# Mixture-of-experts layer of a token tower on one core: gates by way of DRAM, earlier preparation of the next group, matmuls as column halves

## The chip, the cores and the metric

One Trainium2 chip, one core of it. The metric is the device time of one execution in microseconds (us), the median of several executions.

## What is computed

Three blocks follow each other on 64 sequences of 200 tokens with 64 features: a token tower (embedding, two layers of Fourier filter and feed-forward), sigmoid attention, and a mixture of eight experts. The change is in the last one:

```python
logits = xt @ Wr + br
probs = jax.nn.softmax(logits, axis=-1)
top_p, top_idx = jax.lax.top_k(probs, 2)
weights = top_p / top_p.sum(axis=-1, keepdims=True)
xn = (xt - mu) * jax.lax.rsqrt(var + LN_EPS)
xe = xn[None, :, :] * ln_g[:, None, :] + ln_b[:, None, :]
h = jax.nn.gelu(jnp.einsum('end,edh->enh', xe, W1) + b1[:, None, :], approximate=False)
y = jnp.einsum('enh,ehd->end', h, W2) + b2[:, None, :]
sel = jnp.take_along_axis(jnp.transpose(y, (1, 0, 2)), top_idx[:, :, None], axis=1)
out = (weights[:, :, None] * sel).sum(axis=1)
```

Every expert is computed for every token, and the gate of a token for an expert outside its two best is zero.

## The kernel before, in words

All activations stay on the chip. 12,800 tokens are 128 tiles of 100 tokens (S = 100); eight tiles are a group, so there are 16 groups (GROUPS), and a group goes through eight experts. The order of the work is written out by hand, once for each engine, in the function `main` of that engine, which walks over the expert slots e = 0 to 7 of group g. Besides the experts of g it carries the preparation of group g + 1, spread over fixed slots. Semaphores tie the engines together; each engine takes its own instructions strictly in order.

In slot e TensorE makes `up` of expert e (lines 1517 and 1518: the 128x128 half of W1, four times with the high and four times with the low f16 part of the input, 400 columns each, into four PSUM banks m_PH), then `down` of the expert before. `down` first broadcasts the gates of that expert over 64 partitions with two matmuls against a selector (m_PW, L1527) and then makes the second product in f32 (m_PY, L1533, eight instructions in the profile for four matmuls). ScalarE turns m_PH into m_G by four Gelu activations (L1475). VectorE copies the gates out of PSUM (m_WBS, L1371), and forms (m_PY + bias) * gates (m_YW, L1376). GpSimd adds m_YW to the sum of the group (m_ACC, L1437). `up` of the next expert waits for the Gelu that frees its bank, `down` waits for the Gelus of its expert and for the m_YW before it, since there is one bank m_PY.

The preparation of group g + 1 before the change:

- slot 0: VectorE `centre` (L711, L713: sums and the centred tiles). Slot 1: ScalarE `square` (L769). Slot 2: VectorE `squares` (L718), then GpSimd `rstd` (L745 to L748, the last a power). Slot 3: VectorE `scale` (m_XN, L722), and TensorE `transpose_in` behind `down`, eight transposes of 128 columns (L785). ScalarE and VectorE then split the result in high and low f16 parts (`high`, L774, and `low`, L729).
- slot 4: TensorE `logits` (L1500, L1501: sixteen matmuls with 100-column weights and 8 moving columns). Slots 4, 5 and 7: VectorE `route` in three parts (L1335 to L1343, L1346 to L1352, L1356 to L1365); between the second and the third GpSimd makes `exponent` (m_EX, L1429).
- slot 0 of group g + 1 itself: TensorE turns the gates (L1509, eight f16 transposes), ScalarE copies them (m_WT, L1467).
- slot 2: TensorE turns the finished sum of group g - 1 back (`transpose_out`, L1540), VectorE adds it to the activations in slot 3 (`finish`, m_OUT, L1386), and the SyncE queue (SP) stores it.

The first group is prepared at the end of the attention part (`expert_transpose` and its companions), and `begin` routes it.

The attention part, which the change leaves as it is but for the first `transpose_in`, has its own helper `halves` (L1108): a matmul with more than 64 weight columns is written as two, one for output partitions 0 to 63 and one for the rest.

## Time and profile before

| | |
|---|---|
| median of 3 runs | 1439.36 us (1437.79 to 1439.61) |
| the profiled execution | 1441.02 us, of which the span from the first to the last instruction is 1439.2 us |
| mixture-of-experts part | about 987 to 1439 us of the span |
| busy share of the span | TensorE matmul 85%, weight load 57%, VectorE 68%, ScalarE 62%, GpSimd 39% |

A busy TensorE is not one at its peak: matmuls are pipelined, a row's duration reaches over the start of the next row, and so the cost of a matmul is the distance from one start to the next. Rows of the timeline merge like neighbours: "x8" is eight instructions. Line numbers are those of the kernel before.

### The profile page before, as it was taken

What the parts mean: (1) busy time and instruction counts of PE and PEld (TensorE: products, weight loads), DVE (VectorE), ACT (ScalarE), POOL (GpSimd) and SP (SyncE); (2) the same over time, 40 slices, a digit from 0 to 9 for tenths busy, and PEclk for the clock granted to TensorE, in tenths of its full rate; (3) what the DMA queues carried; (4) which work ended last, traced back from release to release, by engine and by line L of the source; (5) the groups of instructions that cost most, each with busy time, mean ns of one, the idle gap of its engine ahead of it and who ended that gap; (6) DMA issues with size and microseconds to landing.
All of it is one profiled execution on the core that took longest, in us unless ns stands there. A gap on an engine that the chain in (4) does not pass through costs nothing. (4 is left out here: it accounts for less than half of the span.)

```text
span 1439.2 us, 34416 instructions
## 1 busy us (share of the span) xinstructions
PE 1219.1 (85%) x12899; PEld 813.5 (57%) x12899; DVE 976.9 (68%) x1822; ACT 890.2 (62%) x1534; POOL 564.9 (39%) x612
## 2 busy tenths in 40 slices
PE   0141579977499999999999999998999999999998
PEld 0041554465377777777777777784444444444443
DVE  2358658944566666767777776665777777878784
ACT  2010027712377777777777777775777777777775
POOL 6777017931112222222222222113555555655653
PEclk9955689988699999999999999998999999999999
DMA  4721130021000000000000000000000000000000
GB/s 57 126 64 20 50 94 1 0 66 43 1 2 3 2 0 0 0 0 0 0 0 0 0 0 0 1 3 1 7 7 7 12 6 6 11 6 6 11 6 12
DMA packets 52791, 22.59 MB, mean 16 GB/s; under 512 B 35069, under 2 KB 50851, under 8 KB 52707
## 3 DMA queue, kind: packets, MB, share of 16 engines
q1 hardware_dynamic: 49535, 18.53, 5.7%
q0 software_dynamic: 3200, 3.28, 1.3%
q8 instruction: 38, 0.62, 0.2%
q14 instruction: 18, 0.15, 0.0%
HBM read 18.37 MB, written 3.43 MB: 15 GB/s over the span
## 5 line engine op out<-in xcount | busy, mean ns | idle before, releaser
L1475 ACT ACTIVATE m_G<-m_PH,B1S,SC 128x400 f32<-128x400 f32 x512 | 309.2, 689 | 70.3 <-PE m_PH L1518 70.3
L1061 ACT ACTIVATE a_AT<-a_PS,SC 100x800 f32<-100x800 f32 x256 | 237.2, 927 | 49.5 <-PE a_PS L1108 45.2
L889 DVE TENSOR_TENSOR a_TS<-a_PTT,a_TS 64x400 f16<-64x400 f32 x256 | 146.5, 572 | 86.9 <-ACT a_TS L1040 82.9
L1108 PE MATMUL a_PS<-a_TS,a_H 128*64 128x200 f16 (+1 forms) x2048 | 200.0, 250 | 0.0
L1108 PE MATMUL a_PS<-a_TS,a_L 128*64 128x200 f16 (+1 forms) x2048 | 199.9, 250 | 0.0
L1196 PE MATMUL a_PO<-a_AT,a_U 100*64 100x200 f32 x2048 | 196.3, 332 | 0.0
L1533 PE MATMUL m_PY<-m_G,W2S 128*64 128x400 f32 x1024 | 194.6, 502 | 0.0
L1437 POOL TENSOR_TENSOR m_ACC<-m_ACC,m_YW 128x400 f32<-128x400 f32 x112 | 116.8, 1043 | 141.9 <-DVE m_YW L1376 141.9
L1517 PE MATMUL m_PH<-m_H,W1S 128*128 128x400 f16 x512 | 172.5, 337 | 0.0
L1518 PE MATMUL m_PH<-m_L,W1S 128*128 128x400 f16 x512 | 171.8, 335 | 0.0
L1040 ACT CAST a_TS<-a_PTT 64x400 f16<-64x400 f32 x256 | 123.8, 484 | 65.2 <-PE a_PTT L1108 62.1
L988 POOL TENSOR_TENSOR a_RS<-a_SS,EPS_L 100x4 f32<-100x4 f32 x32 | 6.4, 201 | 383.1 <-DVE a_SS L865 383.1
L1196 PEld LDWEIGHTS a_PO<-a_AT,a_U 100*64 100x64 f32 x2048 | 146.3, 137 | 14.4
L1108 PEld LDWEIGHTS a_PS<-a_TS,a_L 128*64 128x64 f16 (+1 forms) x2048 | 123.0, 104 | 17.4 <-issue 8.9
L881 DVE COPY a_U<-a_PU 100x512 f32<-100x512 f32 x128 | 88.3, 690 | 65.1 <-PE a_PU L1108 63.8
L1108 PEld LDWEIGHTS a_PS<-a_TS,a_H 128*64 128x64 f16 (+1 forms) x2048 | 122.7, 104 | 16.0 <-issue 7.7
L288 POOL DMA_INDIRECT Z<-in_L_tok_item_emb_dram,IDX x100 | 107.2, 1072 | 33.8 <-issue 30.2
L1376 DVE SCALAR_TENSOR_TENSOR m_YW<-m_PY,B2S,m_WBS 128x400 f32<-128x400 f32 x128 | 81.1, 634 | 54.1 <-PE m_PY L1533 48.5
L1533 PEld LDWEIGHTS m_PY<-m_G,W2S 128*64 128x64 f32 x1024 | 72.2, 137 | 54.2 <-issue 50.5
L1371 DVE COPY m_WBS<-m_PW 128x400 f32<-128x400 f32 x128 | 73.1, 571 | 30.3 <-PE m_PW L1527 25.4
L1517 PEld LDWEIGHTS m_PH<-m_H,W1S 128*128 128x128 f16 x512 | 50.4, 99 | 70.3 <-ACT m_G L1475 42.1
L622 ACT ACTIVATE f_SQ<-f_CEN 100x512 f32<-100x512 f32 x36 | 21.2, 622 | 89.9 <-DVE f_CEN L561 89.9
(227 smaller groups left out, 2308.9 us busy)
## 6 DMA issues: line engine op xcount, KB each, us to landing
T<-kernels_dram SPq DMA_DIRECT2D x32, 312.5 KB
out_dram<-m_OUT SPq DMA_DIRECT2D x16, 200.0 KB
Z<-in_L_tok_item_emb_dram,IDX POOLq DMA_INDIRECT x100, 3.3
W1N<-in_L_ffn_W_dram SPq DMA_DIRECT2D x2, 512.0 KB
POS<-in_L_tok_pos_emb_dram SPq DMA_DIRECT2D x2, 350.0 KB
W1R<-in_L_ffn_W_dram SPq DMA_DIRECT2D x1, 512.0 KB
W2S<-in_L_ffn_W_dram SPq DMA_DIRECT2D x1, 512.0 KB
D1Z<-in_L_tok_d_w_dram SPq DMA_DIRECT2D x2, 128.0 KB
```

Of the source, the lines that this page charges most:

```text
L288: nc.gpsimd.indirect_dma_start(Z[:, t, :], None, emb, bass.IndirectOffsetOnAxis(ap=IDX[:, t:t + 1], axis=0)).then_inc(sem(f"gathered{t // ...
L881: nc.vector.tensor_copy(U[b][:, i, :, :].rearrange("s h d -> s (h d)"), PU[0:S, :]).then_inc(sem("a_u_sb"), 1)
L889: nc.vector.tensor_tensor(ts[other, h % 2, :], PTT[own, 0:NC], ts[own, h % 2, :], ALU.subtract).then_inc(sem("a_tlow"), 1)
L1040: nc.scalar.copy(TS[h // 2 % 2][own, h % 2, :], PTT[own, 0:NC]).then_inc(sem("a_tcast"), 1)
L1061: nc.scalar.activation(AT[k][:], PS[k % 2][0:S, :, 0:NC], ACT.Tanh, scale=SC[0:S, 0:1]).then_inc(sem("a_tanh"), 1)
L1108: last = nc.tensor.matmul(out[lo:hi], w[:, lo:hi], x, **flags)
L1196: last = nc.tensor.matmul(PO[bb * HID:(bb + 1) * HID, 0:SEQ], U[b][:, 2 * bb + jc, h, :], AT[h % 4][:, bb, jc * SEQ:(jc + 1) * SEQ], start ...
L1437: nc.gpsimd.tensor_tensor(ACC[b][:], ACC[b][:], YW[e % 2][:], ALU.add).then_inc(sem("m_acc"), 1)
L1475: nc.scalar.activation(G[e % 2][:, k, c, :], PH[i][:, 0:NC], ACT.Gelu, bias=B1S[:, e, c:c + 1], scale=SC[:, 2:3]).then_inc(sem("m_gelu"), 1)
L1517: nc.tensor.matmul(PH[i][:, 0:NC], w, EH2[b][:, k, :], start=True, stop=False)
L1518: nc.tensor.matmul(PH[i][:, 0:NC], w, EL2[b][:, k, :], start=False, stop=True).then_inc(sem("m_h"), 1)
L1533: last = nc.tensor.matmul(PY[k * HID:(k + 1) * HID, 0:NC], W2S[:, e, c, :], G[e % 2][:, k, c, :], start=(c == 0), stop=(c == 1))
```

## The change

The gates no longer go through f16 high and low parts, a selector matmul and a PSUM copy for each expert. One f32 matmul turns the gates of a whole group to rows (`turn_gates`), VectorE copies them to SBUF (`gates_out`), the SP queue stores them in DRAM and reads them back in eight DMAs (four pairs of experts by two halves of 64 partitions), each broadcast over 64 partitions, into m_WBS, which now holds all eight experts of a group. m_PY has two banks. The preparation of group g + 1 is moved: `centre`, `square`, `squares` and `rstd` to slots 5, 6, 7 and 7 of the group before g, `scale` and `transpose_in` to slot 0, `logits` to slot 1, `route` to slots 1, 2 and 3, `exponent` to slot 2, the turn of the gates to slot 4. Matmuls with more than 64 weight columns are written as two column halves, and the transposes `transpose_in` and `transpose_out` become matmuls with the identity, in halves too. The loops are unrolled differently (`in_order`). The load of the selector goes away.

```diff
+        def column_halves(out, w, x, m, **flags):
+            for lo in range(0, m, HID):
+                hi = min(lo + HID, m)
+                last = nc.tensor.matmul(out[lo:hi], w[:, lo:hi], x, **flags)
+            return last
         def expert_norm_tensor(pe, PT):
             def transpose_in(g, b):
                 pe.wait_ge(sem("m_norm"), g + 1)
-                if not first(g):
-                    pe.wait_ge(sem("m_wt"), g)
...
-                    last = nc.tensor.transpose(PT[t // 4][:, (t % 4) * S:(t % 4 + 1) * S],
-                                               EXN[b][:, t, :, :], EYE[0:S, 0:S])
+                    last = column_halves(PT[t // 4][:, (t % 4) * S:(t % 4 + 1) * S],
+                                         EXN[b][:, t, :, :].rearrange("s d h -> s (d h)"), EYE[0:S, 0:S], P,
+                                         start=True, stop=True)
...
+            def in_order(eng, begin, main):
+                begin()
+                for g in range(4):
+                    main(g, g % 2)
+                with eng.Fori(2, GROUPS // 2 - 1) as i:
+                    for b in range(2):
+                        main(2 * i + b, b)
+                for g in range(GROUPS - 2, GROUPS):
+                    main(g, g % 2)
             @block.sync
...
+                def gates(g):
+                    flat = turn_dram[g].rearrange("s h -> (s h)")
+                    by_token = flat.rearrange("(n s) -> n s", s=S)
+                    by_expert = flat.rearrange("(e k c) -> e k c", e=EXPERTS, k=2)
+                    sp.wait_ge(sem("m_wt"), g + 1)
+                    sp.dma_start(by_token, WT[:]).then_inc(sem("m_gates_stored"), 16)
+                    sp.wait_ge(sem("m_gates_stored"), 16 * (g + 1))
+                    for j in range(EXPERTS // 2):
+                        pair = slice(2 * j, 2 * j + 2)
+                        if g > 0:
+                            sp.wait_ge(sem("m_yw"), EXPERTS * (g - 1) + 2 * j + 2)
+                        for k in range(2):
+                            sp.dma_start(WBS[k * HID:(k + 1) * HID, pair, :],
+                                         by_expert[pair, k, :].partition_broadcast(HID)
+                                         ).then_inc(sem(f"m_gates_loaded{j}"), 16)
+                for g in range(GROUPS):
+                    if g >= 2:
+                        store(g - 2)
+                    gates(g)
...
-                        link(v.tensor_tensor(WG[:], OH1[:], OH2[:], ALU.add))
                         if not first(g):
                             dve.wait_ge(sem("m_wt_ps"), g)
-                        link(v.tensor_copy(WP[:, :, 0:EXPERTS], WG[:]))
-                        v.tensor_tensor(WP[:, :, HID:HID + EXPERTS], WG[:], WP[:, :, 0:EXPERTS],
-                                        ALU.subtract).then_inc(sem("m_wp"), 1)
-                def weigh(n, e):
-                    dve.wait_ge(sem("m_w"), n + 1)
-                    nc.vector.tensor_copy(WBS[e % 2][:], PW[:, 0:NC]).then_inc(sem("m_wbs"), 1)
-                    dve.wait_ge(sem("m_wbs"), n + 1)
+                        v.tensor_tensor(WG[:].rearrange("s (e t) -> s t e", t=GT), OH1[:], OH2[:],
+                                        ALU.add).then_inc(sem("m_wg"), 1)
+                def gates_out(g):
+                    dve.wait_ge(sem("m_wt_ps"), g + 1)
+                    if not first(g):
+                        dve.wait_ge(sem("m_gates_stored"), g * 16)
+                    nc.vector.tensor_copy(WT[:], PWT).then_inc(sem("m_wt"), 1)
+                def weigh(n, e, g):
+                    dve.wait_ge(sem(f"m_gates_loaded{e // 2}"), (g + 1) * 32)
                     dve.wait_ge(sem("m_y"), n + 1)
...
+                def begin():
+                    route(0, 0, 0)
+                    route(0, 0, 1)
+                    centre(1, 1)
+                    route(0, 0, 2)
+                    squares(1, 1)
...
+                def begin():
+                    square(1, 1)
...
-                        nc.tensor.matmul(o, EH2[b][:, t // 4, cols], WRS[:], start=True, stop=False)
-                        last = nc.tensor.matmul(o, EL2[b][:, t // 4, cols], WRS[:], start=False, stop=True)
+                        column_halves(o, EH2[b][:, t // 4, cols], WRS[:], S, start=True, stop=False)
+                        last = column_halves(o, EL2[b][:, t // 4, cols], WRS[:], S, start=False, stop=True)
...
+                def turn_gates(g):
+                    pe.wait_ge(sem("m_wg"), g + 1)
+                    nc.tensor.matmul(PWT, WG[:], EYE[0:S, 0:S], start=True, stop=True).then_inc(sem("m_wt_ps"), 1)
...
-                    nc.tensor.matmul(PH[i][:, 0:NC], w, EH2[b][:, k, :], start=True, stop=False)
-                    nc.tensor.matmul(PH[i][:, 0:NC], w, EL2[b][:, k, :], start=False, stop=True).then_inc(sem("m_h"), 1)
+                    column_halves(PH[i][:, 0:NC], w, EH2[b][:, k, :], P, start=True, stop=False)
+                    column_halves(PH[i][:, 0:NC], w, EL2[b][:, k, :], P, start=False, stop=True).then_inc(sem("m_h"), 1)
+                def down(n, e):
+                    if late(n):
+                        pe.wait_ge(sem("m_yw"), n - 1)
...
                 def main(g, b):
                     nxt, nb = g + 1, 1 - b
                     for e in range(EXPERTS):
                         n = g * EXPERTS + e
                         for i in range(4):
                             up(n, e, b, i)
                         if e > 0:
+                            down(n - 1, e - 1)
...
                         if e == 2 and exists(g - 1):
+                            if exists(nxt):
+                                pe.wait_ge(sem("m_l2"), 2 * nxt + 2)
                             transpose_out(g - 1, nb)
                         if exists(nxt):
-                            if e == 3:
+                            if e == 0:
                                 transpose_in(nxt, nb)
+                            if e == 1:
+                                logits(nxt, nb)
+                            if e == 1 and first(g):
+                                turn_gates(0)
                             if e == 4:
-                                logits(nxt, nb)
+                                turn_gates(nxt)
```

## Rows read from the trace of the kernel before

**Rows 1.** Busy time in a stretch; columns: stretch, us, PE, PEld, DVE, ACT, POOL, TensorE clock

```profile
1030.00:1424.00 394.00, 391.75 (x2592) 181.48 (x2591) 305.93 (x637) 305.45 (x519) 216.99 (x242) 1.00 0.04 8
```

**Rows 2.** Timeline of TensorE, one expert slot: start, duration, what

```profile
1237.19 0.34 PE L1517 MATMUL m_PH<-m_H,W1S 128*128 128x400 f16 x1
...
1238.65 0.36 PE L1527 MATMUL m_PW<-m_WT,SEL 128*64 128x400 f16 x2
1238.84 1.51 PE L1533 MATMUL m_PY<-m_G,W2S 128*64 128x400 f32 x8
1240.28 0.34 PE L1517 MATMUL m_PH<-m_H,W1S 128*128 128x400 f16 x1
```

**Rows 3.** Timeline of TensorE, what a group has besides its slots

```profile
1250.09 0.64 PE L1540 MATMUL m_PT<-EYE,m_ACC 128*100 128x128 f32 x4
...
1253.85 0.91 PE L785 MATMUL m_PT<-EYE,m_XN 100*128 100x100 f32 x8
...
1257.67 0.21 PE L1500 MATMUL m_PT<-WRS,m_H 128*100 128x8 f16 x1
1258.44 0.33 PE L1517 MATMUL m_PH<-m_H,W1S 128*128 128x400 f16 x1
```

**Rows 4.** Timeline of TensorE in the attention part, matmuls already written as halves

```profile
699.80 0.91 PE L1108 MATMUL a_PU<-EYE,a_XN 100*64 100x100 f32 x16
...
703.02 0.34 PE L1108 MATMUL a_PTT<-a_H,AS 128*64 128x400 f16 x2
703.19 0.34 PE L1108 MATMUL a_PTT<-a_L,AS 128*64 128x400 f16 x2
...
985.12 0.65 PE L1108 MATMUL a_PU<-EYE,a_RO 128*64 128x128 f32 x8 [0.62 <-ACT a_RO L1069]
```

**Rows 5.** Timeline of ScalarE, VectorE, GpSimd: the preparation behind `transpose_in`

```profile
1247.12 0.65 ACT L769 ACTIVATE m_SQ<-m_CEN 100x512 f32<-100x512 f32 x1
...
1248.05 0.67 DVE L718 TENSOR_REDUCE m_SS<-m_SQ 100x8 f32<-100x512 f32 x1
...
1249.22 0.20 POOL L745 TENSOR_TENSOR m_RV<-m_SS,EPS_L 100x8 f32<-100x8 f32 x1
...
1250.06 1.65 POOL L748 TENSOR_TENSOR m_RS<-m_VR,NHALF 100x8 f32<-100x8 f32 x1
...
1250.26 0.63 DVE L1376 SCALAR_TENSOR_TENSOR m_YW<-m_PY,B2S,m_WBS 128x400 f32<-128x400 f32 x1 [0.83 <-PE m_PY L1533]
...
1251.11 2.41 ACT L1475 ACTIVATE m_G<-m_PH,B1S,SC 128x400 f32<-128x400 f32 x4 [1.04 <-PE m_PH L1518]
...
1251.68 1.03 POOL L1437 TENSOR_TENSOR m_ACC<-m_ACC,m_YW 128x400 f32<-128x400 f32 x1
...
1251.74 2.05 DVE L722 TENSOR_TENSOR m_XN<-m_CEN,m_RS 100x1024 f32<-100x1024 f32 x1
```

**Rows 6.** Timeline of VectorE and GpSimd: parts two and three of the routing

```profile
1234.83 0.22 DVE L1346 SCALAR_TENSOR_TENSOR m_LOG<-m_OH,m_LOG 100x64 f32<-100x64 f32 x1
...
1237.15 1.65 POOL L1429 TENSOR_TENSOR m_EX<-m_E,m_DF 100x8 f32<-100x8 f32 x1 [1.13 <-DVE m_DF L1352]
...
1241.01 0.16 DVE L1356 TENSOR_SCALAR m_WA<-m_EX 100x8 f32<-100x8 f32 x1
...
1242.78 0.22 DVE L1361 TENSOR_TENSOR m_WG<-m_OH 100x64 f32<-100x64 f32 x1
```

**Rows 7.** Start of the part and TensorE's slot 5 of the first and last group

```profile
992.41 1.64 POOL L1429 TENSOR_TENSOR m_EX<-m_E,m_DF 100x8 f32<-100x8 f32 x1 [8.99 <-DVE m_DF L1352]
...
1012.72 0.33 PE L1517 MATMUL m_PH<-m_H,W1S 128*128 128x400 f16 x1
...
1420.71 0.34 PE L1517 MATMUL m_PH<-m_H,W1S 128*128 128x400 f16 x1
```

**Rows 8.** Busy time and TensorE clock at the start (columns as in rows 1)

```profile
996.00:1000.00 4.00, 2.99 (x16) 1.41 (x18) 1.82 (x3) 3.19 (x6) 0.00 (x0) 0.54 0.00 0
```

**Rows 9.** Waits of the SP queue: for whom, total us, times, longest

```profile
SPq L1305 <- DMA out_dram<-m_OUT: 2.5, 1, 2.5
```

More of the change, by code:

```diff
@@ L241, in _ @@
                         (IOTA[:], iota8.partition_broadcast(S)),
-                        (SEL[:], selector),
                         (LASTW[:], iln_w[1, :].partition_broadcast(S)),
@@ L1287, in build @@
             PT = [pb(st, f"m_PT{i}", [P, 512]) for i in range(2)]
-            PL = PT[0]
+            PL = PT[1]
+            PWT = PT[1][0:EXPERTS * GT, NC:NC + S]
             PH = [pb(st, f"m_PH{i}", [P, 512]) for i in range(4)]
-            PY = pb(st, "m_PY", [P, 512])
-            PW = pb(st, "m_PW", [P, 512])
-            PW16 = PT[1][:, 0:NC].bitcast(F16)
+            PY = [pb(st, f"m_PY{i}", [P, 512]) for i in range(2)]
             out_v = out.rearrange("b (u s) h -> s (b u) h", u=2)
@@ L1297, in exists, with store @@
                 return not isinstance(g, int) or 0 <= g < GROUPS
+            def in_order(eng, begin, main):
[7 more added lines that the diff above has]
+                    main(g, g % 2)
             @block.sync
             def _(sp):
-                for g in range(GROUPS):
+                def store(g):
@@ L1304, in _ @@
+                for g in range(GROUPS):
+                    if g >= 2:
+                        store(g - 2)
+                    gates(g)
+                for g in range(GROUPS - 2, GROUPS):
+                    store(g)
                 for b in range(2):
                     sp.wait_ge(sem(f"m_stored{b}"), 16 * (GROUPS // 2))
-            NR = 20
+            NR = 18
             @block.vector
             def _(dve):
-                nc.vector.memset(WP[:], 0.0).then_inc(sem("m_init"), 1)
@@ L1437, in accumulate @@
                         nc.gpsimd.tensor_tensor(ACC[b][:], ACC[b][:], YW[e % 2][:], ALU.add).then_inc(sem("m_acc"), 1)
-                def begin(g, b):
-                    if first(g):
-                        exponent(0, 0)
+                def begin():
+                    exponent(0, 0)
+                    rstd(1, 1)
                 def main(g, b):
@@ L1447, in main @@
                         if exists(nxt):
-                            if e == 2:
-                                rstd(nxt, nb)
-                            if e == 3:
+                            if e == 0:
                                 logit_scale(nxt, nb)
-                            if e == 6:
-                                exponent(nxt, nb)
+                        if exists(g + 2) and e == 7:
+                            rstd(g + 2, b)
                         if e > 0:
@@ L1516, in up @@
                     w = W1S[:, e, c * P:(c + 1) * P]
-                    nc.tensor.matmul(PH[i][:, 0:NC], w, EH2[b][:, k, :], start=True, stop=False)
-                    nc.tensor.matmul(PH[i][:, 0:NC], w, EL2[b][:, k, :], start=False, stop=True).then_inc(sem("m_h"), 1)
-                def down(n, e, b, group):
-                    if not first(n):
-                        pe.wait_ge(sem("m_wbs"), n)
-                        pe.wait_ge(sem("m_yw"), n)
-                    if e == 0:
-                        pe.wait_ge(sem("m_wt"), group + 1)
-                    for k in range(2):
-                        last = nc.tensor.matmul(PW[k * HID:(k + 1) * HID, 0:NC], SEL[:, e, :], WT[b][:, k, :],
-                                                start=True, stop=True)
-                    last.then_inc(sem("m_w"), 1)
+                    column_halves(PH[i][:, 0:NC], w, EH2[b][:, k, :], P, start=True, stop=False)
[3 more added lines that the diff above has]
+                        pe.wait_ge(sem("m_yw"), n - 1)
                     pe.wait_ge(sem("m_gelu"), 4 * n + 4)
@@ L1539, in transpose_out, with begin @@
                     for p in range(GT // 2):
-                        last = nc.tensor.transpose(PT[0][0:S, p * P:(p + 1) * P], ACC[b][:, p * S:(p + 1) * S], EYE[:])
+                        last = column_halves(PT[0][:, p * P:(p + 1) * P], ACC[b][:, p * S:(p + 1) * S], EYE[:], S,
+                                             start=True, stop=True)
                     last.then_inc(sem("m_ot"), 1)
-                def begin(g, b):
-                    if first(g):
-                        logits(0, 0)
+                def begin():
+                    logits(0, 0)
                 def main(g, b):
```

97 lines of the change are left out of this document (38 added, 59 removed).

## The prediction

> **What bounds the kernel now.** I first read the busy time of the middle of the expert part: TensorE is busy for 391.75 of 394 us at the full clock, the other engines for 305 or less [rows 1]. So a microsecond taken from TensorE's own queue counts, unless an input is late there. Next the timeline of one slot: `up` starts at 1237.19, the gate broadcast 1.46 later, `m_PY` 0.19 after that, and the next `up` 1.44 later: 3.09 us a slot, with no wait [rows 2]. In `up` a matmul of 400 columns can be told to cost 0.17: the halves in attention start 703.19 - 703.02 = 0.17 apart, as a pair [rows 4]. Eight make 1.35, not 1.46. The eight m_PY rows are four pairs and last 1.51 with a tail of about 0.17 [rows 2], so a pair takes 0.336 and all of them 1.345, not 1.44. The missing 0.1 on either side is the passage between weights of 128 columns and of 64; it is absent in attention, where all are halves.
>
> The rest of a group is the eight gate transposes, the outward transposes (0.64 by their row), the inward ones (0.91), and the logits, 1258.44 - 1257.67 = 0.77 [rows 3]. What one of them costs is its row less the tail of about 0.17 that lies under the next: 0.48 and 0.74. From slot 5 of group 0 to slot 5 of group 15 are 1420.71 - 1012.72 = 407.99 us [rows 7], 27.2 a group.
>
> **The slot after.** The two broadcasts go (0.19), both passages go (about 0.2), and nothing is added: 8 x 0.168 + 4 x 0.336 = 2.69, a gain of 0.40 a slot or 3.2 a group. ScalarE needs 2.41 for the four Gelus [rows 5], so it doesn't bind; VectorE loses the PSUM copy.
>
> **A rule against it.** Would halves cost more than one wide matmul? The pair of 400 columns in attention is 0.17 apart, like a wide one [rows 4]. The Trainium skill speaks against the change here: in "TensorE: Matmul & The Clock Gate", Weight-path perf modes, only a full 128-column weight in a type other than f32 gets the fast load, and in "TensorEngine Tiling (Array Packing)", Restrictions, column tiling switches it off. By that rule the loads of the halves might come to the surface and a slot would not reach 2.69; by the rows they stay hidden at 400 columns, and for the 8-column logits no row here shows it. I take the rows.
>
> **The other pieces of a group.**
> - `transpose_in`: eight f32 tiles of 100 moving columns. As halves, attention's four tiles make sixteen instructions in eight pairs and last 0.91 [rows 4], as long as the eight single transposes of now [rows 3]: a pair costs what a transpose cost, 0.086, and a tile needs two pairs, as an f32 product is two passes. Sixteen pairs: 1.37, up from 0.74.
> - `transpose_out`: four tiles, eight pairs. Four pairs last 0.65 [rows 4], as four transposes do now (0.64) [rows 3]: 0.109 each, 0.87 in all, up from 0.48.
> - Turn of the gates: one f32 matmul, two passes of 100 columns at 0.086: 0.17.
> - `logits`: sixteen pairs for sixteen matmuls. No row shows halves with 8 moving columns. Lower bound 0.45, if a pair gets cheaper with the width of its weights (64 for 100 columns of 0.77/16 = 0.048); upper bound 1.5, if both halves are paid in turn. I take 0.75, the present cost, since pairs elsewhere cost what one did.
>
> Sum without waits: 8 x 2.69 + 1.37 + 0.87 + 0.17 + 0.75 = 24.7.
>
> **Waits that take their place.** The preparation is moved, but the distance from `square` to `transpose_in` stays two slots, and these get 0.8 shorter; the outward transposes no longer lie between. Count from the start of `up` in slot 6. Gelus start 0.54 later (1251.11 [rows 5] against 1250.09 + 0.48 = 1250.57 [rows 3]) and free ScalarE at 2.83; `square` 0.65: 3.48. The m_YW of slot 5 can start 1.61 after its `down` (1250.26 [rows 5] against 1250.09 - 1.44 [rows 2, 3]), at 2.96, and takes 0.63; VectorE's sums 0.67 behind it: 4.23. GpSimd has the 1.03 of m_ACC for that m_YW until 4.69; from L745 to the end of L748 are 2.49 (1249.22 to 1251.71) [rows 5]: 7.18. m_XN 2.05, and TensorE starts 2.11 after it (1251.74 to 1253.85) [rows 3, 5]: 9.32. TensorE itself would be ready after three slots, at 8.07. So it waits 1.25 in every group, where now the chain ends within 0.2 of `down`: 1253.85 against 1250.57 + 3.09 = 1253.66 [rows 2, 3].
>
> Then the routing. Count from the start of `up` in slot 1. Slot 2 begins at 3.44, slot 3 at 7.0 (outward transposes), slot 4 at 9.7; TensorE reaches the turn of the gates at 12.4. VectorE: m_YW of expert 1 at 6.4; part two of `route` 6.95 to 9.2 (2.25, to just before 1237.15); `exponent` 1.65: 10.9; part three to WG 2.0 (1241.01 to 1243.0) [rows 6]: 12.95. A wait of 0.6. Both waits are behind each other on TensorE, and `up` of the next slot is queued behind them; who waits for that is ScalarE, which has slack.
>
> A group then takes 24.7 + 1.25 + 0.6 = 26.55, against 27.2.
>
> The gates' way through DRAM: the copy to rows is done at about 14, and they are first needed near 29 of the same count. A store of 200 KB landed 2.5 after its wait began [rows 9]; a store and a load are 5 to 6, so 9 us are to spare. On SP the store of the output queues behind the last pair of loads, which waits for expert 7; the output buffer is wanted two groups later, so this costs nothing. If the cover were gone, each us would count in full.
>
> **Start.** Here the change loses. TensorE now needs group 1 normalised before `up` of expert 1. `exponent` starts at 992.4 now [rows 7], about 0.3 sooner with two setup instructions gone, ends near 993.8; route part three 1.4, sums 0.67, rstd 2.5, m_XN 1.2 to 2.05 (shorter with GpSimd idle): `transpose_in` at 999.8. Meanwhile TensorE has idled ten us. After a shorter idle it shows 0.54 of its clock [rows 8], half speed, 1.2 GHz, so I take 2.7 for these: 1002.5. Expert 1, `down` 0, logits and the turn: 1006.5. Then store, load and their issues, 5.5: first m_YW at 1012. From there VectorE is the chain: m_YW 0.6, route one 2.3, m_YW 0.6, route two 2.2, exponent 1.7, route three 2.1, turn: 1022. Half clock after this second idle, about 2. Attention's end is 0.5 longer (its own `transpose_in`). Slot 5 of group 0 starts at 1024.7, against 1012.7: a loss of 12, uncertain by 4 either way. The dropped selector load lies under the gathers: nothing.
>
> **End.** Group 14 to 15 prepares nothing: 8 x 2.69 + 0.87 = 22.4. Behind slot 5 of group 15 three slots gain 1.2, the wait for the single m_PY 0.8 more, and the outward turn loses 0.4: 1.6 gained.
>
> **Sum.** 14 x 26.55 + 22.4 = 394.1 against 407.99: -13.9. With +12.0 and -1.6: -3.5 on the profiled execution, whose 1441.02 stands 1.7 above the median of the runs. Taken off the median: **1435.9 us**, 0.24% faster. What a measurement can tell from no change is about 0.2%, 2.9 us.
>
> **Rivals.**
> - *All of TensorE's gain comes through*: m_XN wins its race against m_ACC, `exponent` is early, and both waits vanish: 14 x 1.85 = 26 less, 1410. For it: m_XN lost that race by 0.06 only (1251.68, 1251.74 [rows 5]). Against: the slots get shorter and no link of the chain does.
> - *Logits paid twice* (the slower side): the loads of the 64- and 36-column halves follow each other, with 8 columns to hide them; a pair costs 0.094, not 0.047. 16 x 0.047 x 15 = 11.3 more: 1447. It decides from 0.074 a pair on, where the 3.5 turn into +2.9. The fast-load rule of the skill bears on this too. Against it: pairs of 100 f32 columns show no such cost.
> - *The first trip through DRAM is slow*: the eight loads share the queue, and the first pair lands after 10 us, not 5.5; all of VectorE's chain slips: 1440.5, no change. For it: nothing in the trace reads one row 64 times.
> - *The change doesn't do what it says*: halves run one after the other, a slot gains 2.7. Rows 4 exclude it nearly.
>
> **How the numbers follow.** The forecast has 0.50, by itself 1428 to 1443 (start by 4, waits by 0.3 a group each way). Full gain 0.14, logits twice 0.22, slow trip 0.11, the last 0.03. The range takes in all but the full gain and the last case: 1424 to 1449. Faster: 0.28 of the forecast, 0.14, and 0.02 of the slow trip, 0.44. Within 0.2%: 0.16, 0.01 and 0.06, 0.23. Slower: 0.06 of the forecast, 0.21, 0.03 and 0.03, 0.33.
>
> **What would show it.** Slots of 2.69 from `up` to `up`; idle of TensorE ahead of `transpose_in` near 1.2 and ahead of the turn of the gates near 0.6 in every group; `transpose_in` 1.37, `transpose_out` 0.87, logits 0.75 long; slot 5 of group 0 near 1024.7. I am wrong if slots stay above 2.8, if the idle ahead of `transpose_in` is under 0.5, or if the first m_YW comes well before or after 1012.

## The result, and the profile after

The changed kernel takes 1441.48 us (median of 20 runs, 1439.05 to 1444.37); the kernel before, run on the same chip, takes 1439.39 (20 runs, 1437.45 to 1441.88). The ratio is 1.0015, with a 95% interval from 1.0009 to 1.0021: slower by 0.15%, where the forecast was 0.24% faster. The profiled execution took 1440.26 us, of which the span is 1438.3. So a large change moved almost nothing, and the question is where TensorE's gain went.

The busy time of the same 394 us as before, to be read against [rows 1] (columns as there):

```profile
1030.00:1424.00 394.00, 366.25 (x4001) 283.93 (x3998) 246.50 (x508) 301.50 (x515) 219.54 (x242) 1.00 0.26 70
```

TensorE is busy for 366.25 of 394 us, not 391.75. The work left it and idle time came in its place. The timeline of TensorE in one group shows where: `down` in slot 0, `transpose_in` behind it, slot 1 with the logits, slot 2 with `transpose_out`, slot 3, and the turn of the gates at the end of slot 4.

```profile
1220.06 1.60 PE L1557 MATMUL m_PY<-m_G,W2S 128*64 128x400 f32 x8
1222.75 1.59 PE L779 MATMUL m_PT<-EYE,m_XN 100*64 100x100 f32 x32 [1.09 <-DVE m_XN L720]
1224.17 0.34 PE L779 MATMUL m_PH<-m_H,W1S 128*64 128x400 f16 x2
...
1225.52 1.52 PE L1557 MATMUL m_PY<-m_G,W2S 128*64 128x400 f32 x8
1226.87 0.18 PE L779 MATMUL m_PT<-WRS,m_H 128*64 128x8 f16 x2
...
1227.29 0.35 PE L779 MATMUL m_PH<-m_H,W1S 128*64 128x400 f16 x1
...
1230.00 1.10 PE L779 MATMUL m_PT<-EYE,m_ACC 128*36 128x128 f32 x16
1230.88 0.40 PE L779 MATMUL m_PH<-m_H,W1S 128*64 128x400 f16 x2
...
1233.57 0.40 PE L779 MATMUL m_PH<-m_H,W1S 128*64 128x400 f16 x2
...
1234.92 1.57 PE L1557 MATMUL m_PY<-m_G,W2S 128*64 128x400 f32 x8
1237.35 0.30 PE L1541 MATMUL m_PT<-EYE,m_WG 100*64 100x100 f32 x1 [0.85 <-DVE m_WG L1396]
```

`up` and `down` now take 1.35 each, a slot 2.70 (1233.57 - 1230.88 = 2.69 is one; before it was 3.09 [rows 2]). The pieces cost 1224.17 - 1222.75 = 1.42, 1227.29 - 1226.87 = 0.42 and 1230.88 - 1230.00 = 0.88. A `down` costs 1.345, so TensorE was ready for `transpose_in` at 1221.40 and started 1.35 later, and ready for the turn at 1236.27 and started 1.08 later.

The engines that TensorE waits for, on either side of these two waits (VectorE, then GpSimd):

```profile
1220.57 2.05 DVE L720 TENSOR_TENSOR m_XN<-m_CEN,m_RS 100x1024 f32<-100x1024 f32 x1 [0.91 <-POOL m_RS L746]
...
1227.97 1.03 DVE L1370 TENSOR_TENSOR m_LOG<-m_LOG,BR 100x64 f32<-100x64 f32 x1
...
1230.48 0.63 DVE L1411 SCALAR_TENSOR_TENSOR m_YW<-m_PY,B2S,m_WBS 128x400 f32<-128x400 f32 x1 [0.19 <-DVE m_OH L1376]
...
1235.04 1.00 DVE L1389 TENSOR_SCALAR m_WA<-m_EX 100x8 f32<-100x8 f32 x1 [0.44 <-POOL m_EX L1469]
...
1237.02 0.27 DVE L1396 TENSOR_TENSOR m_WG<-m_OH 100x64 f32<-100x64 f32 x1
```

```profile
1220.50 1.04 POOL L1477 TENSOR_TENSOR m_ACC<-m_ACC,m_YW 128x400 f32<-128x400 f32 x1
...
1233.36 1.65 POOL L1469 TENSOR_TENSOR m_EX<-m_E,m_DF 100x8 f32<-100x8 f32 x1 [1.14 <-DVE m_DF L1385]
1234.97 1.04 POOL L1477 TENSOR_TENSOR m_ACC<-m_ACC,m_YW 128x400 f32<-128x400 f32 x1
```

m_WA works on 100 x 8 values and took 0.16 before [rows 6]. Here it takes 1.00 and ends (1236.04) as m_ACC does (1236.01). m_XN (2.05) starts 0.07 behind an m_ACC too. In the kernel before it was m_WB that met an m_ACC in this part of the routing (its lines view, 1080 to 1400 us; columns: busy, mean ns of one, idle before):

```profile
L1337 DVE TENSOR_TENSOR m_LOG<-m_LOG,BR 100x64 f32<-100x64 f32 x12 | 9.6, 800 | 0.4
L1358 DVE TENSOR_TENSOR m_WB<-m_EX,m_WA 100x8 f32<-100x8 f32 x11 | 8.7, 788 | 0.4
```

Slot 5 starts at 1020.21 in group 0, at 1048.74 in group 1, at 1398.64 in group 14 and at 1421.12 in group 15:

```profile
1020.21 0.36 PE L779 MATMUL m_PH<-m_H,W1S 128*64 128x400 f16 x1
...
1048.74 0.36 PE L779 MATMUL m_PH<-m_H,W1S 128*64 128x400 f16 x1
...
1398.64 0.36 PE L779 MATMUL m_PH<-m_H,W1S 128*64 128x400 f16 x1
...
1421.12 0.33 PE L779 MATMUL m_PH<-m_H,W1S 128*64 128x400 f16 x1
```

From group 0 to 15 these are 400.91 us (407.99 before [rows 7]): 7.1 won. The 13 groups in the middle take 349.90, 26.92 each. They took 27.31 each before (slot 5 starts at 1039.95 in group 1 and at 1394.98 in group 14), so a middle group gained only 0.4, and 13 of them 5.1. The last interval, in which nothing is prepared, gained 3.2, and the first lost 1.3.

The start, VectorE and SP, then TensorE:

```profile
991.66 0.28 DVE L1396 TENSOR_TENSOR m_WG<-m_OH 100x64 f32<-100x64 f32 x1
...
995.07 1.22 DVE L720 TENSOR_TENSOR m_XN<-m_CEN,m_RS 100x1024 f32<-100x1024 f32 x1 [2.59 <-POOL m_RS L746]
...
1003.63 0.25 DVE L1403 COPY m_WT<-m_PT 64x100 f32<-64x100 f32 x1 [2.72 <-PE m_PT L1541]
1010.18 0.63 DVE L1411 SCALAR_TENSOR_TENSOR m_YW<-m_PY,B2S,m_WBS 128x400 f32<-128x400 f32 x1 [6.30 <-DMA m_WBS<-turn_dram]
```

```profile
984.06 0.20 PE L779 MATMUL m_PT<-WRS,m_H 128*64 128x8 f16 x2 [1.76 <-PEq L799]
...
996.35 2.94 PE L779 MATMUL m_PT<-EYE,m_XN 100*64 100x100 f32 x32 [8.73 <-DVE m_XN L720]
...
1010.87 2.61 PE L1557 MATMUL m_PY<-m_G,W2S 128*64 128x400 f32 x8 [3.22 <-DVE m_YW L1411]
...
1020.20 0.30 PE L1541 MATMUL m_PT<-EYE,m_WG 100*64 100x100 f32 x1 [3.38 <-DVE m_WG L1396]
```

From the first logits to slot 5 of group 0 are 36.15 us; before they were 1012.72 [rows 7] less 987.54 (its first logits), 25.18. So 11.0 are lost at the start, 7.1 won in the groups and 1.3 at the end (from slot 5 of group 15 to the end of the span 17.2 against 18.5): the expert part is 2.6 longer. Ahead of it the profiled execution of after happens to be 3.5 shorter (984.06 against 987.54). In the profiles of the other runs the first logits start between 985.4 and 988.5, whatever the kernel, so this is not a gain of the change.

### The profile page after: what moved, and what is told of

It is laid out like the page before. It is cut to its first block and busy times, and to the rows that moved or that the text cites. A ratio compares the mean times of both kernels' runs of the same rounds, so it can differ in the third digit from the quotient of the medians.

```text
span 1438.3 us, 37163 instructions
## 1 busy us (share of the span) xinstructions
PE 1183.8 (82%) x14403; PEld 921.8 (64%) x14403; DVE 908.2 (63%) x1676; ACT 879.6 (61%) x1518; POOL 566.4 (39%) x612
## 3 DMA queue, kind: packets, MB, share of 16 engines
q1 hardware_dynamic: 69103, 45.04, 12.4%
HBM read 44.46 MB, written 3.84 MB: 34 GB/s over the span
## 5 line engine op out<-in xcount | busy, mean ns | idle before, releaser
L1557 PE MATMUL m_PY<-m_G,W2S 128*64 128x400 f32 x1024 | 207.7, 504 | 3.5 <-DVE m_YW L1411 3.2
L779 PE MATMUL m_PH<-m_H,W1S 128*64 128x400 f16 x1024 | 188.4, 337 | 0.0
L779 PE MATMUL m_PH<-m_L,W1S 128*64 128x400 f16 x1024 | 187.4, 336 | 0.0
L1557 PEld LDWEIGHTS m_PY<-m_G,W2S 128*64 128x64 f32 x1024 | 106.3, 138 | 37.1 <-issue 8.0
L779 PEld LDWEIGHTS m_PH<-m_L,W1S 128*64 128x64 f16 x1024 | 97.8, 111 | 15.4 <-issue 2.7
L779 PEld LDWEIGHTS m_PH<-m_H,W1S 128*64 128x64 f16 x1024 | 97.0, 111 | 14.1 <-issue 0.8
```

The lines of the kernel that those rows point to most:

```text
L779: last = nc.tensor.matmul(out[lo:hi], w[:, lo:hi], x, **flags)
L1557: last = nc.tensor.matmul(PY[e % 2][k * HID:(k + 1) * HID, 0:NC], W2S[:, e, c, :], G[e % 2][:, k, c, :], start=(c == 0), stop=(c == 1))
```

## The experiments

Each run stands beside runs of the kernel before, whose median moved a little (1440.09, 1438.49 and 1440.08 us in the three sets). What a run wins against the changed kernel is therefore worked out from the ratios: its ratio to the kernel before, less the 1.0015 of the change, times 1439.4 us.

**Preparation one slot sooner.** In the changed kernel `centre`, `square`, `squares` and `rstd` move from slots 5, 6, 7, 7 to 4, 5, 6, 6.

```diff
-                        if exists(g + 2) and e == 7:
+                        if exists(g + 2) and e == 6:
                             squares(g + 2, b)
```

> The changed kernel with one edit: centre, square, squares and rstd of group g + 2 each one expert slot sooner (4, 5, 6, 6 for 5, 6, 7, 7). Theory (the serial chain over four engines ends 1.35 us after TensorE wants to start transpose_in, once in a group): the wait ahead of transpose_in goes, 14 x 1.35 = 19 us less than the changed kernel, some 1422 us. Rival (TensorE isn't what the group waits for: what this wait gives back another takes, the one ahead of the turn of the gates above all): no change, and that wait grows from 1.1 towards 2.4 us.

1423.37 us, ratio 0.9881 (0.9865 to 0.9896): 19 us less than the change. The lines view of this kernel (1080 to 1360 us; columns: busy, mean ns of one, idle before):

```profile
L779 PE MATMUL m_PT<-EYE,m_XN 100*64 100x100 f32 x352 | 18.2, 249 | 0.0
L720 DVE TENSOR_TENSOR m_XN<-m_CEN,m_RS 100x1024 f32<-100x1024 f32 x11 | 13.4, 1218 | 0.0
...
L1541 PE MATMUL m_PT<-EYE,m_WG 100*64 100x100 f32 x22 | 4.2, 275 | 10.5 <-DVE m_WG L1396 10.5
```

No idle time is left ahead of `transpose_in`. m_XN no longer meets m_ACC and takes 1.218 us, not 2.05. The wait ahead of the gates stays, 0.95 in each of eleven groups (this view counts from the end of the row before, and so shows less than the 1.08 between starts). From one `transpose_in` to the next a middle group takes 25.67 us, not 26.92: of the 1.35 that TensorE had waited, 1.25 came through. Up to the second `transpose_in` another 3.1 were won: the 1.35 ahead of it, and 1.7 in slots 5 and 6 of group 0, which ran at the full clock here (2.72 and 2.69 from `up` to `up`, granted clock 1.00) and partly at half clock in the profile of the change (4.13 and 2.98, granted clock 0.66 in slot 5). TensorE idles 3.38 us ahead of slot 5 in both profiles, so that idle time alone does not decide the clock, and whether the move had a part in keeping it is open.

**Turn of the gates one slot later** (`turn_gates` and `gates_out` in slot 5, not 4).

```diff
-                            if e == 4:
+                            if e == 5:
                                 turn_gates(nxt)
```

> The changed kernel with one edit: the turn of the gates and their copy in expert slot 5 for 4. Theory (the routing chain on VectorE and GpSimd ends 1.1 us after TensorE wants the gates, and a slot of 2.7 us is more than that): the wait goes, 15 x 1.1 = 16 us less than the changed kernel, some 1425 us; the gates are then in DRAM 2.7 us later, with about 9 us to spare. Rival (the trip through DRAM is nearly late already): VectorE waits for the loaded gates, and the gain is half or less.

1422.2 us, ratio 0.9876 (0.9861 to 0.9891): 20 less than the change. The same view:

```profile
L779 PE MATMUL m_PT<-EYE,m_XN 100*64 100x100 f32 x352 | 17.5, 252 | 11.5 <-DVE m_XN L720 11.5
...
L1541 PE MATMUL m_PT<-EYE,m_WG 100*64 100x100 f32 x22 | 3.7, 249 | 0.0
```

The second wait is gone, the first is as it was. A middle group takes 25.76 us, 1.16 less than in the change, and up to the second `transpose_in` another 4.0 were won. That no later wait takes its place also says that the gates' trip through DRAM had more than a slot to spare.

**Both together.**

> The changed kernel with both moves together: centre, square, squares and rstd one slot sooner, and the turn of the gates one slot later. Theory (the two waits of a group are separate, each is paid in full, and behind both lies nothing but TensorE's own work): TensorE's work of a group is 8 x 2.70 + 1.42 + 0.89 + 0.20 + 0.42 = 24.5 us; the period goes from 26.9 to 24.5 and the time to about 1405 (1441.5 less 15 x 2.4 = 36). Rival A (another engine binds behind TensorE, VectorE or GpSimd, which has the whole preparation in fewer slots): the period stays above 25.2 and the time above 1414. Rival B (the two moves disturb one another, as both put work into slots 4 to 6): one wait comes back, 1418 or more.

1406.42 us, ratio 0.9779 (0.9762 to 0.9795). Its busy time (columns as in rows 1):

```profile
1030.00:1370.00 340.00, 340.00 (x3814) 278.31 (x3812) 226.77 (x500) 284.32 (x486) 208.85 (x234) 1.00 0.31 76
```

This is 34 less than the change. TensorE is busy all the time. A group takes 24.51 us in the timeline, which is the sum of its pieces: 8 x 2.70 + 1.42 + 0.88 + 0.20 + 0.42 = 24.5. In the groups the two waits are separate and add: 1.25 and 1.16 a group alone, 2.41 together. At the start they do not: up to the second `transpose_in` the two moves win 3.1 and 4.0 us alone and 4.5 together. All three profiles have the full clock from slot 5 of group 0 on, so each count holds the same 1.7 us of clock, which can be won only once. So 2.6 of the difference between 34 and 19 + 20 lie at the start.

**Expert 2's sum cut to eight columns**, in the changed kernel. The other 392 columns of one expert are missing from the output.

```diff
+                        m = 8 if e == 2 else NC
-                        nc.gpsimd.tensor_tensor(ACC[b][:], ACC[b][:], YW[e % 2][:], ALU.add).then_inc(sem("m_acc"), 1)
+                        nc.gpsimd.tensor_tensor(ACC[b][:, 0:m], ACC[b][:, 0:m], YW[e % 2][:, 0:m],
+                                                ALU.add).then_inc(sem("m_acc"), 1)
```

> The changed kernel, in which GpSimd adds only 8 of the 400 columns of expert 2's m_YW to the sum of the group (the other columns of that expert are missing from the output); all else is as it was. In the changed kernel the addition of expert 2 runs from 1234.97 to 1236.01, and m_WA on VectorE, 0.16 us in the kernel before, runs from 1235.04 to 1236.04. Theory (VectorE's instruction cannot proceed while GpSimd's runs, and this is what makes the wait ahead of the turn of the gates 1.08 and not 0.6 or less): m_WA takes under 0.3, m_WG comes 0.8 sooner, TensorE waits 0.3 ahead of the turn, and the time falls by 15 x 0.8 = 12 us to about 1429. Rival (m_WA is late for another reason, as a slower read of m_EX just written): m_WA stays at 1.00 and the time moves by less than 2.

1429.63 us, ratio 0.9927 (0.991 to 0.9944): 13 less. VectorE and GpSimd:

```profile
1230.13 0.17 DVE L1389 TENSOR_SCALAR m_WA<-m_EX 100x8 f32<-100x8 f32 x1 [0.44 <-POOL m_EX L1469]
```

```profile
1228.44 1.65 POOL L1469 TENSOR_TENSOR m_EX<-m_E,m_DF 100x8 f32<-100x8 f32 x1 [1.14 <-DVE m_DF L1385]
1230.06 0.20 POOL L1478 TENSOR_TENSOR m_ACC<-m_ACC,m_YW 128x8 f32<-128x8 f32 x1
```

m_WA has the same input at the same distance (0.44 behind m_EX) and takes 0.17 as soon as GpSimd is done at once. So its 1.00 was time in which it stood while GpSimd's addition ran. TensorE, ready for the turn at 1231.35 in this kernel (`down` at 1230.00 and 1.345), started it at 1231.62: 0.27 later, not 1.08. So 0.81 of that wait hung on the addition, and a middle group takes 26.09 us, 0.83 less.

**Group 1 prepared three slots later within group 0**, its own slots shifted, and the gates of group 0 turned before the first second product.

```diff
+                        off = 3 if first(g) else 0
                         if exists(nxt):
-                            if e == 0:
+                            if e == off:
                                 scale(nxt, nb)
...
+                        if e == 1 and first(g):
+                            turn_gates(0)
                         if e > 0:
```

> The changed kernel with group 1 prepared within group 0 three slots later, as in the kernel before (square in slot 1, squares and rstd 2, scale and transpose_in 3, logits 4, routing 4 to 6, turn of the gates 7), and the gates of group 0 turned before the first second product. Groups 1 to 15 as in the changed kernel. Theory (the start loses 11 us to the chain ahead of the first transpose_in and to the trip through DRAM, and about 1.7 more to half clock after the second idle stretch): 10 to 13 us less than the changed kernel, some 1430 us, 0.6 per cent under the kernel before. Rival (the trip through DRAM and VectorE's chain set the start alone): 3 us or less.

1438.21 us, ratio 0.9982 (0.9973 to 0.9992): 5 less, where 10 to 13 were expected, so the theory missed. TensorE's waits in this kernel:

```profile
995.34 0.30 PE L1548 MATMUL m_PT<-EYE,m_WG 100*64 100x100 f32 x1 [2.94 <-DVE m_WG L1396]
...
1004.00 2.50 PE L1564 MATMUL m_PY<-m_G,W2S 128*64 128x400 f32 x8 [2.87 <-DVE m_YW L1411]
...
1009.62 2.93 PE L779 MATMUL m_PT<-EYE,m_XN 100*64 100x100 f32 x32 [3.13 <-DVE m_XN L720]
```

The copy of the gates came 7 us sooner (996.48), but now nothing lay between it and the first m_YW (1003.31, 6.8 later), and `squares` of group 1, queued behind that m_YW on VectorE, waited for the DRAM trip too. The experiment moved two things, and one took back a part of what the other gave.

**Only the gates of group 0 sooner**: turned and copied before `transpose_in` of group 1, all else as in the change.

```diff
+                        if e == 0 and first(g):
+                            turn_gates(0)
                         if exists(nxt):
                             if e == 0:
                                 transpose_in(nxt, nb)
                             if e == 1:
                                 logits(nxt, nb)
-                            if e == 1 and first(g):
-                                turn_gates(0)
```

> The changed kernel, with the gates of group 0 turned and copied before transpose_in of group 1, not behind the logits of group 1; nothing else. In the changed kernel m_WG of group 0 is there at 991.9, the copy m_WT is made at 1003.6 and the first m_YW comes 6.5 us after it, at 1010.2, while the second product of expert 0 is ready at 1003. Theory (the way through DRAM stands on the critical path at the start, and only there): the store leaves near 993, the loads have landed by 999, the first m_YW comes at 1003, and the kernel gets 6 to 7 us shorter, about 1435. Rival (the start is set by the chain of VectorE and GpSimd that prepares group 1 and routes it, and the trip runs beside it): the first m_YW comes at 1003, but the time moves by less than 2.

1434.07 us, ratio 0.9969 (0.9958 to 0.998): 7 less. The timeline has m_WT at 994.96 and the first m_YW at 1005.59, behind m_PY and no longer behind a DMA:

```profile
994.96 0.25 DVE L1403 COPY m_WT<-m_PT 64x100 f32<-64x100 f32 x1
...
1005.59 0.63 DVE L1411 SCALAR_TENSOR_TENSOR m_YW<-m_PY,B2S,m_WBS 128x400 f32<-128x400 f32 x1 [2.33 <-PE m_PY L1557]
```

From the first logits (986.53) to slot 5 of group 0 (1015.71) are 29.2 us, 7.0 less than in the change. So 7 of the 11 us lost at the start were the wait for the gates' trip, and its cause the place of the turn, which came 11 us after m_WG was there (991.94 in the change), not the trip's length. Slots 5 and 6 of group 0 ran at the full clock here too, 1.7 us on top in this profile; the medians show 7 in all.

**The clock kept**: 44 matmuls of 400 columns, then 58, whose result nobody reads, while TensorE waits for the first `transpose_in`.

```diff
+                        if e == 0 and first(g):
+                            for r in range(44):
+                                nc.tensor.matmul(PY[1][:, 0:NC], W1S[:, 0, 0:P], EH2[0][:, 0, :],
+                                                 start=True, stop=True)
```

> The changed kernel, with 44 matmuls of 400 columns more, whose result nobody reads, into the idle bank m_PY, while TensorE waits for the first transpose_in of the expert part (8.7 us idle, behind which the granted clock is at its half level, 1.2 GHz, from 990.8 to 1000.8). They are added work and change no output. Theory (the half clock at the start costs what the rows at both levels differ by: transpose_in 2.94 against 1.42, the first up 0.33 against 0.17 a pair): the clock stays at 2.4 GHz up to transpose_in, the copy of the gates comes 2.5 us sooner, and the time is 2 to 3 us shorter, near 1439. Rival (the later idle stretches, from 1007.5 and from 1016.8, set the start, and what is won is waited out there): under 1 us. In neither case does the loss at the start, 11 us, go by more than a quarter.

With 44: 1440.53 us, ratio 1.0007 (0.9997 to 1.0016), about 1 less than the change, with intervals that overlap. The clock was full through the added matmuls, but they ended 2.4 us before `transpose_in` could start, and it ran at half clock all the same (2.94 us, granted clock 0.51). So this run did not make its condition. The clock came back sooner behind it, in the middle of the next `up`: m_WT came 18.6 after the first logits and not 19.6, and as the trip to the first m_YW took 6.55 again, slot 5 of group 0 came 1.0 sooner too (35.2 for 36.15).

> As the kernel with 44 added matmuls whose result nobody reads, now with 58, so that they end about when m_XN is there; with 44 TensorE was idle for 2.4 us behind them and transpose_in still ran at 1.2 GHz (2.94 us). Theory (with no idle time the clock stays at 2.4 GHz, and the half clock at the start is worth what the rows differ by): transpose_in 1.42, m_WT 2.5 us sooner than in the changed kernel counted from the first logits, the time 2 to 3 us shorter than the changed kernel, near 1439. Rival (the later idle stretches of group 0, 3.2 and 3.4 us, take back what is won): m_WT is sooner by that much, but slot 5 of group 0 by less than 1.

With 58: 1441.01 us, ratio 1.0009 (0.9999 to 1.0018), not to be told from the change and under the 2 to 3 us that were expected. TensorE:

```profile
986.58 0.18 PE L779 MATMUL m_PT<-WRS,m_H 128*64 128x8 f16 x2 [1.76 <-PEq L799]
...
990.13 9.99 PE L1587 MATMUL m_PY<-m_H,W1S 128*128 128x400 f16 x58
1000.05 1.59 PE L779 MATMUL m_PT<-EYE,m_XN 100*64 100x100 f32 x32
...
1022.63 0.30 PE L1541 MATMUL m_PT<-EYE,m_WG 100*64 100x100 f32 x1 [3.37 <-DVE m_WG L1396]
1022.64 0.36 PE L779 MATMUL m_PH<-m_H,W1S 128*64 128x400 f16 x1
...
1025.37 0.33 PE L779 MATMUL m_PH<-m_H,W1S 128*64 128x400 f16 x1
```

`transpose_in` now ran at 2.4 GHz (1.59 where it was 2.94), though 1.2 later, counted from the first logits, than in the change (13.5 against 12.3), since the added matmuls were still running when m_XN was done (998.72). m_WT (1005.08) came 18.5 after the first logits and not 19.6: 1.1 sooner, where the full clock would have given about 2.4 without that delay. Then the trip to the first m_YW (1012.63) took 7.55 us, where it took 6.55 in the change, and slot 5 of group 0 came 36.1 after the first logits, as before. Slot 5 itself lasted 2.73 us (1022.64 to 1025.37) and not 4.13, at the full clock behind 3.37 us of idle time. But the kernel with the preparation one slot sooner, which has no added matmuls, kept its clock there too, behind 3.38. So this is not to be credited to the added matmuls. The two runs win about 1 us each by the medians, which the intervals do not tell from nothing. Neither had the full clock at the first `transpose_in` without a delay, so what the half clock costs there stays open: up to 2.4 by the rows, little next to the 11 us of the start.

**True transposes**, on the kernel with both waits moved away: `transpose_in` and `transpose_out` as they were before the change.

```diff
-                    last = column_halves(PT[t // 4][:, (t % 4) * S:(t % 4 + 1) * S],
-                                         EXN[b][:, t, :, :].rearrange("s d h -> s (d h)"), EYE[0:S, 0:S], P,
-                                         start=True, stop=True)
+                    last = nc.tensor.transpose(PT[t // 4][:, (t % 4) * S:(t % 4 + 1) * S],
+                                               EXN[b][:, t, :, :], EYE[0:S, 0:S])
```

> As the kernel with both waits moved away, with transpose_in and transpose_out as they were before the change: eight and four true transposes of 128 and 100 weight columns, not matmuls with the identity in halves. Theory (an f32 matmul is two passes, a transpose one, and with the waits gone TensorE's own work binds): 0.68 and 0.41 less a group, given back in part by four passages between 128 and 64 weight columns of 0.1 each: 0.7 less a group, 10 us in all against the kernel with both waits moved away, near 1395. Rival (behind the moves another engine or a wait binds): under 3 us less. Second rival (the passage costs more at small tiles than at 400 columns): 0 to 5 less.

1395.71 us, ratio 0.9705 (0.9689 to 0.9721): 11 less than the kernel with both waits moved away (0.9779), as expected. A middle group takes 23.92 us, not 24.51. So the matmul form, with its double number of pairs, costs 0.6 a group where nothing waits. What it cost in the changed kernel, with the waits in place, no run tests.

**All moves together**, with the gates of group 0 turned sooner, and then the same with the logits wide.

> All that helped in one kernel: the preparation one slot sooner, the turn of the gates one slot later, true transposes, and the gates of group 0 turned before transpose_in of group 1. Theory (the terms add, as each stands on TensorE's path at a place of its own): 1395.7 of the kernel without the last of these, less the 4 to 7 us that the earlier turn of group 0 was worth, and a few more if the half clock of slots 4 to 7 of group 0 (2 us in all) goes with the idle time: 1386 to 1391. Rival (in group 0 the turn of the gates of group 1 and VectorE's chain behind it now bind, as the turn stands in slot 5): under 3 us less, 1393 or more.

1389.3 us, ratio 0.9647 (0.9631 to 0.9663), 3.5% faster than before the change, and 8 us less than the kernel before it in this list, from which only the sooner turn of group 0 tells it apart. TensorE is busy throughout (columns as in rows 1):

```profile
1030.00:1360.00 330.00, 330.00 (x3266) 210.13 (x3263) 224.31 (x496) 282.69 (x483) 206.11 (x229) 1.00 0.31 78
```

> As the kernel with all moves, but the logits written as before the change, sixteen matmuls with 100 weight columns, not thirty-two with 64 and 36. Theory (halves of 8 moving columns are the cheaper form: a pair of them starts 0.027 after the one before, the wide one 0.047 to 0.048): 0.33 more a group, up to 0.2 more for two passages between weights of 100 and 64 columns: 5 to 8 us slower than the kernel with all moves. Rival (the loads of the halves are paid in turn and lie elsewhere, as in a longer start of the next up): as fast or faster than the kernel with all moves.

1395.9 us, ratio 0.9693 (0.9677 to 0.9709): 6.6 more. The logits of this kernel:

```profile
1052.88 1.51 PE L1556 MATMUL m_PY<-m_G,W2S 128*64 128x400 f32 x8
1054.32 0.21 PE L1534 MATMUL m_PT<-WRS,m_H 128*100 128x8 f16 x1
...
1055.15 0.36 PE L779 MATMUL m_PH<-m_H,W1S 128*64 128x400 f16 x2
```

Wide, they take 0.83 from their first start to the next `up`, in halves 0.42 (above), and `down` ahead of them costs 1.44, not 1.345: the passage is paid.

**Only `up` as halves**, in the kernel before; nothing else of the change.

```diff
-                    nc.tensor.matmul(PH[i][:, 0:NC], w, EH2[b][:, k, :], start=True, stop=False)
+                    column_halves(PH[i][:, 0:NC], w, EH2[b][:, k, :], P, start=True, stop=False)
```

> The kernel before with one edit: the first product (up) written as column halves, nothing else. Theory (0.09 us is lost at each passage between 128-column and 64-column weights): the slot falls from 3.09 to 2.91 us, in four of eight slots by 0.09 only since the wide transposes and logits then have passages of their own; about 17 us less TensorE time, of which a new wait ahead of transpose_in takes back 5, so 1427 us. Rival (the 0.09 belong to the change from f16 to f32 or to the waits ahead of the products, not to the width): the slot stays at 3.09, no change. Second rival (the loads of 64-column weights are slower and show): slower.

1434.39 us, ratio 0.9964 (0.9951 to 0.9978): 5 less than before, where 13 were expected. A slot without other pieces fell from 3.09 to 2.87 (from one broadcast of gates to the next, in the timeline: 1204.10 - 1201.24 = 2.86), about as the passages say (2.91 was expected). The slots with pieces did not: their wide pieces still have passages around them, and the one with the turn of the gates grew from 3.63 to 3.84. The lines view (1080 to 1400 us):

```profile
L792 PE MATMUL m_PT<-EYE,m_XN 100*128 100x100 f32 x96 | 10.9, 256 | 2.4 <-DVE m_XN L722 1.6
...
L1516 PE MATMUL m_PT<-m_EYE,m_WP 100*128 100x100 f16 x88 | 5.8, 209 | 3.6 <-DVE m_WP L1372 3.6
```

Ahead of `transpose_in` TensorE idles for 2.4 us in these twelve groups (0.7 in the kernel before), ahead of the turn for 3.6 (1.2), now behind VectorE: waits at the same two places as in the change, at a smaller size. They begin as soon as a slot gets shorter.

## Why the prediction was wrong

The sum failed at the term "a group then takes 26.55"; it takes 26.92 in the 13 middle groups. Point by point:

- **The slot**: 2.69 forecast, 2.70 measured, and passages as halves remove them, shown by `up` alone. By the Trainium skill, "TensorE: Matmul & The Clock Gate", Weight-path perf modes, the fast load is lost with a part of the columns. The trace agrees: one load of 128 columns took 99 ns on the mean in the kernel before (L1517), one of 64 columns 111 now (L779). But it does not come to the surface at 400 columns, as a pair still costs 0.17.
- **The pieces**: `transpose_in` 1.42 (1.37), `transpose_out` 0.88 (0.87), turn 0.2 (0.17): right. The logits took 0.42, below the lower bound 0.45 and far from the 0.75 taken. The sum without waits, 24.7, is 24.5 in the kernel that has none.
- **The wait ahead of `transpose_in`**: 1.25 forecast, 1.35 measured. The chain of the working had a slip that hardly moves it: ScalarE is free at 0.54 + 2.41 = 2.95, not 2.83, which puts VectorE's sums at 4.27 and not 4.23.
- **The wait ahead of the turn of the gates**: 0.6 forecast, 1.08 measured. This is the step that failed: the term was put at half its size. By the rows it has three parts. TensorE reached it at 1236.27, 12.1 after slot 1 began and not 12.4, since the logits were 0.33 cheaper. That did not help VectorE, because part one of `route` (with m_LOG at 1.03) now held m_YW of expert 1 (the 0.19 ahead of 1230.48). And part three ended at 13.1, not 12.95: m_WA stood for 0.84 while m_ACC ran, where in the 2.0 taken from the kernel before m_WB had stood for 0.6. With GpSimd's addition out of the way the wait was 0.27 (the run with expert 2's sum cut). So nearly all that the cheaper logits saved turned into waiting, which is read from the rows and was not tried by itself, and both waits together are 2.43 a group, not 1.85. Against the forecast a group is 26.92 - 26.55 = 0.37 longer, or, unrounded, 5.1 us over 14 groups.
- **The start**: counted from the first logits, slot 5 of group 0 came 11.0 later (11.5 forecast), the first m_YW at 26.1 (24.5). From there to slot 5 the chain took 10.0, as the sum had it from 1012 to 1022. The 2 that the sum added for half clock ahead of slot 5 did not come there. They came behind it, in slots 5 and 6 of group 0 (4.13 and 2.98 from `up` to `up`, 2.70 otherwise): 1.7 us behind the point up to which the start was summed, and only in some of the profiles. That the start came out within 0.5 of the forecast is therefore luck in part: 1.6 too late up to the first m_YW and 2 too much behind it cancel. The sum had the gates' trip on the path, rightly; it did not ask whether a different order would hide it, which is worth 7 us.
- **The end**: last interval 22.48 (22.4), 1.3 gained behind it (1.6).

Together: 5.1 + 1.7 = 6.8 too little won in the groups, less 0.5 too much charged at the start, and 0.3 at the end: the expert part came out 2.6 longer, not 4.0 shorter. The miss is 5.6 us, or 0.4% of the time. The measured 1441.48 lies within the range, but the change made the kernel slower and not faster.

Of the rivals, *all of the gain comes through* is what the kernel with both moves does: 1406, where the rival said 1410. *Logits paid twice* is excluded: halves are the cheaper form. *The first trip is slow*: 6.55 us from the copy to the first m_YW, not 5.5, but not ten for a load either. *The change doesn't do what it says* is excluded by the slot.

So a gain of some 2.8 a middle group was there from the start (27.3 to 24.5), and the order of the work took back 2.4 of it as two waits, and 11 us once, at the start. Two moves of one slot give the first back, one move of the first turn gives 7 of the 11.

## What to carry to other kernels

When the bound engine gets faster, write its slots down again together with the chain of every other engine: a piece prepared "two slots ahead" is prepared less time ahead when slots shrink, and a chain that just kept up becomes a wait. A term of the bound engine that turns out cheaper can be worth nothing while a wait stands behind it, if the chain that is waited for does not get shorter with it; so compare forms of a matmul once more when the waits are gone. An order that is right in the steady state should be read again for the first group, where the idle engine may be free to start the long trip at once.

## What the hardware showed that was not expected

- A small VectorE instruction stands while a GpSimd addition of 128 x 400 f32 runs: m_WA (100 x 8) 1.00 us against 0.17, m_LOG (100 x 64) 1.03 against 0.23 at the start, where GpSimd has nothing to add; the large m_XN 2.05 against 1.22. Where the addition was cut to 0.20 us, m_WA took 0.17. Not every instruction stands: a reduction of the routing (m_M, 1231.28, 0.22 us) ran at its usual length inside an m_ACC (1231.19 to 1232.22), and the m_EQ behind it (1231.53, tensor against tensor) took 0.77 for 0.22. So moving one of them by a microsecond moves the other engine's chain by up to 0.8.
- A pair of halves (64 and 36 weight columns, 8 moving columns) starts 0.026 after the one before (16 pairs in 0.42), a single matmul with 100 weight columns 0.048 [rows 3]. Two small matmuls cost half of one wide one.
- The trip of 25 KB to DRAM and back as eight broadcast loads of 200 KB took 6.5 to 7.6 us from the copy to the first use, and its spread of 1 us is as large as what either run with added matmuls won up to the copy.
- After 58 added matmuls the clock stayed at 2.4 GHz through `transpose_in` (granted clock 1.00, 1.59 us); after 44 and 2.4 us of idle time it was at 1.2 GHz (0.51, 2.94 us).
